# Graph update with residual and layer norm: c2 added by VectorE, the last scaling done by ScalarE

**Profile.** One profiled execution on the slowest core, in us unless ns is written; L12 is line 12 of the kernel. 1 busy time (PEld: TensorE's weight loads), 2 busy tenths in 40 slices (PEclk: granted clock), 3 DMA queues, 4 the chain that ended last, 5 costly groups with the idle time before them and its releaser, 6 DMA issues.

```text
span 1161.5 us, 27882 instructions
## 1 busy us (share of the span) xinstructions
PE 1097.6 (94%) x6730; PEld 839.7 (72%) x6730; DVE 1003.6 (86%) x3410; ACT 580.3 (50%) x1275; POOL 766.0 (66%) x795
## 2 busy tenths in 40 slices
PE   1779999999999999999999999999999999999982
PEld 1457777777777777777777777777777777777762
DVE  5548988989999989999999999998999999999884
ACT  0145555555555555555555555555555555555531
POOL 6777777777777776776776766766766767764000
PEclk9899999999999999999999999999999999999997
DMA  6259988988888888888888888888888888888661
GB/s 177 69 140 258 256 244 263 262 242 264 253 245 262 247 251 257 245 248 259 248 244 251 257 251 249 253 254 245 254 258 239 256 258 244 254 255 241 190 174 58
DMA packets 276445, 272.23 MB, mean 234 GB/s; under 512 B 35325, under 2 KB 201239, under 8 KB 276415
## 3 DMA queue, kind: packets, MB, share of 16 engines
q1 hardware_dynamic: 197469, 194.17, 58.0%
q0 software_dynamic: 25088, 51.43, 15.2%
q10 hardware_dynamic: 53858, 26.29, 8.1%
HBM read 194.28 MB, written 77.48 MB: 234 GB/s over the span
## 4 chain that ended last, share of the span: by engine, by line
PE 91%; DVE 4%; ACT 1%; DMA 1%; issue 1%; POOL 1%; SPq 0%; ACTq 0%; DVEq 0%; POOLq 0%
PE pZn L639 15%; PE pHn L626 14%; PE pHn L623 14%; PE pM L607 8%; PE pAU L616 7%; PE pXdH L601 7%; PE pXdH L603 7%; PE pXn L595 7%; PE pZn L637 4%; PE pXs L586 4%; PE pXdH L586 4%; DVE stats L995 1%; DMA xd<-in_x_dram,gi 1%; DVE on L1010 1%; DVE on L991 1%
## 5 line engine op out<-in xcount | busy, mean ns | idle before, releaser
L440 POOL DMA_INDIRECT xs<-in_x_dram,gi x392 | 387.4, 988 | 177.1 <-issue 113.9
L440 POOL DMA_INDIRECT xd<-in_x_dram,gi x392 | 374.1, 954 | 119.6 <-issue 115.6
L626 PEld LDWEIGHTS pHn<-lm,agw 128*128 128x128 f32 x1568 | 205.9, 192 | 93.7 <-issue 93.7
L1010 DVE TENSOR_SCALAR on<-on,mv,rstd 128x128 f32<-128x128 f32 x784 | 221.0, 363 | 7.1
L639 PEld LDWEIGHTS pZn<-u,hn 128*128 128x128 f32 x1568 | 206.0, 192 | 7.2
L707 ACT ACTIVATE h<-h,b1c 128x512 f32<-128x512 f32 x98 | 70.8, 722 | 278.3 <-DVE h L959 278.3
L626 PE MATMUL pHn<-lm,agw 128*128 128x128 f32 x1568 | 206.6, 275 | 0.0
L639 PE MATMUL pZn<-u,hn 128*128 128x128 f32 x1568 | 206.6, 275 | 0.0
L623 PE MATMUL pHn<-xnT,u1a 128*128 128x512 f32 x392 | 200.6, 594 | 0.0
L991 DVE TENSOR_TENSOR on<-pZn,xn 128x512 f32<-128x512 f32 x196 | 135.1, 689 | 52.6 <-PE pZn L639 41.9
L731 ACT ACTIVATE hn<-pHn,c1c 128x512 f32<-128x512 f32 x196 | 134.8, 688 | 87.0 <-PE pHn L626 83.7
(11 more groups left out here) (104 smaller groups left out, 1139.9 us busy)
## 6 DMA issues: line engine op xcount, KB each, us to landing
agw<-agu_d SPq DMA_DIRECT2D x784, 64.5 KB
xn<-in_x_dram SPq DMA_DIRECT2D x98, 512.0 KB
out_dram<-on SPq DMA_DIRECT2D x97, 512.0 KB
agu_d<-agu ACTq DMA_DIRECT2D x98, 258.0 KB
wb<-ws_d SPq DMA_DIRECT2D x98, 256.0 KB
mk<-mask_d SPq DMA_DIRECT2D x98, 128.0 KB
xs<-in_x_dram,gi POOLq DMA_INDIRECT x392
xd<-in_x_dram,gi POOLq DMA_INDIRECT x392
```

The source lines that it names most:

```text
L440: pool.indirect_dma_start(rows[:, u, j, :], None, x[:, :], bass.IndirectOffsetOnAxis(ap=gi[:, u, k, j:j + 1], axis=0)).then_inc(gathered[u ...
L626: last = nc.tensor.matmul(pHn[:, :].rearrange("p (g j q) -> p j g q", j=G, q=P // G)[:, j], agw[:, u, b * G + j, 0:D], lm[:, b * G + j, :] ...
L1010: last = nc.vector.tensor_scalar(z[:, g, :], z[:, g, :], mv[:, b, g, 0:1], rstd[:, b, g:g + 1], ALU.subtract, ALU.mult)
```

**Old kernel.**

| what | value |
|---|---|
| median of 3 runs | 1162.82 us (1160.92 to 1163.43) |
| the profiled execution's own time, and its span | 1163.21 us, 1161.5 us |
| PE busy | 1097.6 us, 94% |
| DVE busy | 1003.6 us, 86% |
| POOL busy (GpSimd) | 766.0 us, 66% |
| ACT busy | 580.3 us, 50% |
| granted TensorE clock, mean | 0.99 |
| DMA share and rate, 300 to 700 us | 0.87, 251 GB/s |
| ACT's root on 128x4 (L735), mean of one, 200 to 1000 us | 284 ns |

**Task.**

```python
# x (100000, 128) f32; src, dst (50000,) int32, dst sorted; w = edge_weight (50000,)
def _L0_gnn_ref(h, w, src, dst, W1, b1, W2, b2, U1, c1, U2, c2):
    n = h.shape[0]
    msg_in = jnp.concatenate([h[src], h[dst], w[:, None]], axis=1)
    msg = jax.nn.relu(msg_in @ W1 + b1) @ W2 + b2
    agg = jax.ops.segment_max(msg, dst, num_segments=n)
    deg = jax.ops.segment_sum(jnp.ones((dst.shape[0],), jnp.int32), dst, num_segments=n)
    agg = jnp.where((deg > 0)[:, None], agg, jnp.zeros((), h.dtype))
    upd_in = jnp.concatenate([h, agg], axis=1)
    return jax.nn.relu(upd_in @ U1 + c1) @ U2 + c2
x = _layernorm(x + _L0_gnn_ref(x, edge_weight, src, dst, W1, b1, W2, b2, U1, c1, U2, c2), axis=-1)
# _layernorm: (x - mean) / sqrt(var + 1e-5)
```

**Modification.** The prologue for c2 (its three parts, the matrix of ones, the trip through DRAM) and the matmul of L637 are gone. A transfer puts c2 in all 128 partitions (`c2b`). DVE adds it to `xn` into `on` in two halves (`shift_rows`) at the end of the iteration before the node part, and the residual sum adds `pZn` to that. The scaling (x - mean) * rstd becomes rstd * x + offset: DVE computes the offset (`scales`), and ACT does the four 128-column scalings of each half (`normalise`), those of half 1 in the next iteration between its first node ReLU and the share rows, those of half 0 at the end of the iteration. The index copies into `gi` go from the beginning of an iteration to its end, ahead of that scaling.

```diff
@@ sync @@
-            sp.dma_start(row2[0:1, :], c2.rearrange("(a d) -> a d", a=1)).then_inc(rows_in, 16)
+            sp.dma_start(c2b[:, :], c2.rearrange("(a d) -> a d", a=1).broadcast_to([P, D])).then_inc(c2_in, 16)
...
-            sp.wait_ge(zeroed, 1)
-            sp.wait_ge(parts_ok, 1)
-            sp.dma_start(part_d.rearrange("(o c) d -> o (c d)", o=1),
-                         part2[0:1].rearrange("p c d -> p (c d)")).then_inc(parts_out, 16)
-            sp.wait_ge(parts_out, 16)
-            sp.dma_start(c23[0:3, :].rearrange("c (g d) -> c g d", g=G),
-                         part_d.rearrange("c (a d) -> c a d", a=1).broadcast_to([3, G, D])).then_inc(parts_in, 16)
@@ tensor @@
-                nc.tensor.matmul(pZn[b][:, :], ones[:, :], c23[:, :], start=True, stop=False)
                 for j in range(G):
                     last = nc.tensor.matmul(pZn[b][:, j * P:(j + 1) * P], hn[:, b, j * P:(j + 1) * P], u2[:, :],
-                                            start=False, stop=(j == G - 1))
+                                            start=True, stop=True)
...
-            pe.wait_ge(parts_in, 16)
@@ scalar @@
+            def normalise(i, u, b):
+                act.wait_ge(offset_ok, 2 * (R * i + u) + b + 1)
+                for g in range(G):
+                    z = on[:, u, b * G + g, :]
+                    last = nc.scalar.activation(z, z, ACT.Identity, bias=offset[:, b, g:g + 1],
+                                                scale=rstd[:, b, g:g + 1])
+                last.then_inc(norm_ok, 1)
+
             def iteration(i, u):
...
-                if real(*at(i, u, R)):
-                    gather_rows(*at(i, u, R))
                 if real(i, u):
                     edge_relu(i, u)
                 if real(*node_past):
@@
                 if real(*node):
                     node_rows_T(*node, 1)
                     node_relu(*node, 0)
+                if real(*node_past):
+                    normalise(*node_past, 1)
                 if real(*edge_past):
...
                 if real(*node_next):
                     node_rows_T(*node_next, 0)
+                if real(*at(i, u, R + 1)):
+                    gather_rows(*at(i, u, R + 1))
+                if real(*node):
+                    normalise(*node, 0)
 
             edge_rows_T(0, 0)
+            gather_rows(1, 0)
@@ vector @@
+            def shift_rows(i, u, b):
+
+                dve.wait_ge(xn_in[u], 16 * (i + 1))
+                if b == 0 and reused(i):
+                    dve.wait_ge(on_out[u], 16 * i)
+                half = slice(b * G, (b + 1) * G)
+                nc.vector.tensor_tensor(on[:, u, half, :], xn[:, u, half, :],
+                                        c2b[:, :].rearrange("p (a d) -> p a d", a=1).broadcast_to([P, G, D]), ALU.add
+                                        ).then_inc(shifted, 1)
+
             def residual(i, u, b):
...
-                if b == 0 and reused(i):
-                    dve.wait_ge(on_out[u], 16 * i)
+                dve.wait_ge(shifted, n + 1)
                 nc.vector.tensor_tensor(z, pZn[b][:, :].rearrange("p (g d) -> p g d", g=G),
-                                        xn[:, u, b * G:(b + 1) * G, :], ALU.add).then_inc(added, 1)
+                                        z, ALU.add).then_inc(added, 1)
...
-            def normalise(i, u, b):
+            def scales(i, u, b):
...
                 nc.vector.reciprocal(rstd[:, b, :], std[:, b, :]).then_inc(rstd_ok, 1)
                 dve.wait_ge(rstd_ok, n + 1)
-                for g in range(G):
-                    last = nc.vector.tensor_scalar(z[:, g, :], z[:, g, :], mv[:, b, g, 0:1], rstd[:, b, g:g + 1],
-                                                   ALU.subtract, ALU.mult)
-                last.then_inc(norm_ok, 1)
+                nc.vector.scalar_tensor_tensor(out=offset[:, b, :], in0=mv[:, b, :, 0], scalar=-1.0,
+                                               in1=rstd[:, b, :], op0=ALU.mult, op1=ALU.mult).then_inc(offset_ok, 1)
 
             def iteration(i, u):
...
                 if real(*node):
-                    normalise(*node, 0)
+                    scales(*node, 0)
                     residual(*node, 1)
...
                 if real(*node):
-                    normalise(*node, 1)
+                    scales(*node, 1)
+                if real(*node_next):
+                    shift_rows(*node_next, 0)
+                    shift_rows(*node_next, 1)
```

More of the change, by code:

```diff
@@ L54, in build @@
         ws_d = nc.dram_tensor("ws_d", (EP,), f32).ap()
-        part_d = nc.dram_tensor("part_d", (3, D), bf16).ap()
         src_d, dst_d = (nc.dram_tensor(n, (E, 1), i32).ap() for n in ("src_d", "dst_d"))
@@ L65, in build @@
         ident = sb("ident", [P, P])
-        row2 = sb("row2", [1, D])
-        part2 = sb("part2", [1, 3, D], bf16)
         w1w = sb("w1w", [P, 1])
-        c23 = sb("c23", [P, G * D], bf16)
-        ones = sb("ones", [P, P], bf16)
+        c2b = sb("c2b", [P, D])
         ints = sb("ints", [P, 3, CH, P], i32)
@@ L139, in build @@
         rstd = sb("rstd", [P, 2, G])
+        offset = sb("offset", [P, 2, G])
         late_i = sb("late_i", [P, 1], i32)
@@ L159, in build @@
         consts_ok = sem("consts_ok")
-        zeroed = sem("zeroed")
         ident_ok = sem("ident_ok")
         weights_in = sem("weights_in")
-        rows_in = sem("rows_in")
+        c2_in = sem("c2_in")
         dst_in = sem("dst_in")
@@ L170, in build @@
         scratch_ok = sem("scratch_ok")
-        parts_ok = sem("parts_ok")
-        parts_out = sem("parts_out")
-        parts_in = sem("parts_in")
         scratch_out = sem("scratch_out")
@@ L200, in build @@
         lm_ok = sem("lm_ok")
+        shifted = sem("shifted")
         added = sem("added")
@@ L205, in build @@
         rstd_ok = sem("rstd_ok")
+        offset_ok = sem("offset_ok")
         norm_ok = sem("norm_ok")
@@ L397, in _ @@
             pool.memset(ident[:, :], 0.0).then_inc(ident_ok, 1)
-            pool.memset(c23[:, :], 0.0).then_inc(zeroed, 1)
             pool.wait_ge(ident_ok, 1)
@@ L766, in _ @@
             root(*at(0, 0, STEPS - 1), 1)
+            normalise(*at(0, 0, STEPS - 1), 1)
             act.wait_ge(flag_ok, 2)
@@ L804, in _ @@
             nc.vector.memset(tally[:, 1:2], 1.0)
[L805 to L813, removed]
+            nc.vector.memset(mask0[:, :], NEG).then_inc(consts_ok, 1)
             dve.wait_ge(dst_in, 16 * 6)
@@ L888, in _ @@
             table(2, ends_t[:, 1, :], pXdH)
[L889 to L892, removed]
             link(nc.vector.scalar_tensor_tensor(out=ldf[:, :], in0=flat[1], scalar=float(-SKIP), in1=lastf[:, :],
@@ L1001, in residual @@
                 last.then_inc(var_ok, 1)
-            def normalise(i, u, b):
-                z = on[:, u, b * G:(b + 1) * G, :]
+            def scales(i, u, b):
                 n = 2 * (R * i + u) + b
@@ L1031, in iteration @@
                 if real(*node):
-                    normalise(*node, 1)
+                    scales(*node, 1)
+                if real(*node_next):
+                    shift_rows(*node_next, 0)
+                    shift_rows(*node_next, 1)
             locate()
             dve.wait_ge(weights_in, 16 * NW)
+            dve.wait_ge(c2_in, 16)
             weigh(0, 0)
```

**Estimate beforehand.** The prediction took TensorE to bound the loop: removing 196 c2 matmuls at 0.21 us saves 41 us, written as 1162.8 - 41 = 1121.5 us, with a range from 1115 to 1137 us.

**After the run.** Run time went down by 3.5%.

| | us |
|---|---|
| kernel before, 4 runs | 1162.41 (1160.92 to 1163.43) |
| changed kernel, 4 runs | 1121.23 (1119.70 to 1122.78) |
| ratio, with its 95% interval | 0.9647 (0.9627 to 0.9666) |
| span of the profiled execution | 1118.1, granted clock 0.99 |

The kernel became 41 us faster. The page of the changed kernel, parts 1 and 4; the chain answers to the earlier trace rows.

What follows compares the result with a forecast made beforehand.

Steps and rivals of the forecast that it cites:

- The slot of the matmul: On TensorE, each removed c2 matmul frees 0.21 us, the distance to the next matmul's start, not its 0.38 us record.
- That all of it lies on the path: TensorE's loop: all 196 x 0.21 = 41 us shorten the time; an iteration falls to some 10.55 us.
- VectorE's work an iteration: VectorE loses eight scalings, about 2.2 us together, gets two additions and two tiny operations, and stays below 10.55 us.
- The additions of c2: On VectorE, two additions an iteration near 0.695 us each, priced by a 512-column operation.
- the forecast 0.4 us: On VectorE, additions ahead of the running maximum delay it about 0.4 us, previously spent waiting for TensorE.
- I forecast 8.7 us an iteration: ScalarE's busy time grows from 5.9 to about 8.7 us an iteration, with eight scalings at 0.3 to 0.38 us each.
- The second ReLU: On ScalarE, it should still end just before TensorE wants it, with a few tenths of a us to spare.
- The strongest way to the other side: Scalings at 0.688 us bring ScalarE above 11.4 us an iteration, time about 1,210 us; slower overall had chance 0.04.
- The forecast that GpSimd keeps up: GpSimd needs some 10.3 us for eight gathers with issue gaps; its 57.5 us of index waits in 73 iterations shrinks.

**Why the prediction was right, and which step behind it was not.**

**The main cause.** The kernel got 41 us faster because TensorE, which bounds it, lost the c2 matmul: with that matmul alone put back (fed with zeros) the changed kernel took 1158.4 us against 1121.2. But the matmul's time can be had only because the scaling of half 0 left VectorE: the kernel before with the matmul alone taken out took 1142.2 us, half of the gain; with the scaling of half 0 on ScalarE as well it took 1118.2 us, and with that of half 1 instead 1143.7 us.

**The slot of the matmul.** I took the distance of 0.21 us to the next matmul, not the record's 0.38 us, and 196 of them as 41 us. The run with the matmul put back gives 0.204 us each and 37 us in all. The Trainium skill, page "TensorE: Matmul & The Clock Gate", section "Back-to-back issue gap", states about 216 ns for an isolated matmul of 512 columns at full clock, and about 131 ns for one in a sustained stream of weight loads and matmuls. The trace's 0.21 us, for one bf16 matmul between f32 ones, agrees with the first and not with the second.

**That all of it lies on the path.** It does in the changed kernel, whose iteration fell from 10.99 to 10.54 us (10.55 was forecast). The rest of the change without the matmul's removal is worth 4.6 us (1158.4 us with the matmul put back, against 1163.0 for the kernel before, timed together), which the prediction did not have; the 37 and the 4.6 make up the 41. So it is luck that the total came out within a microsecond: the slot was 4 us too large in sum, and a term of 4.6 us was missing. (The last subtraction was also 0.3 us off: 1162.8 less 41 is 1121.8, not 1121.5.) No run isolates the 4.6 us, but the traces place them. With the matmul in both kernels, the group ahead of the message matmul starts 0.907 us before it in the kernel before and 0.891 us with the matmul put back in the changed one, and the share 0.903 and 0.873 us behind it; all other distances are the same. That is 0.046 us an iteration, or 4.5 us in 98, at the matmul that waits for the edge ReLU: the loop described under VectorE touched the kernel before already.

**VectorE.** This is the step that was right in its number and wrong in its reason. I summed VectorE's work an iteration, found it below 10.55 us, and concluded that VectorE would not hold up the kernel. The sum was right: in the changed kernel it is 84% busy and TensorE hardly waits for it. But the sum is not what decides. With the matmul alone out, I expected 1121 to 1127 us by the same reasoning and measured 1142.2. What holds that kernel is a loop of waits through three engines: the first update (pZn of half 0) on TensorE, VectorE's work from the first residual sum to the edge sum, ScalarE's edge ReLU, TensorE's messages (pM) and share (pAU, the part of the node ReLU's input that comes from the running maximum), and the first update again. In one iteration it takes 10.62 us where TensorE's own work takes 10.54. The kernel without the matmul was then run with the scaling of one half on ScalarE, once half 0 and once half 1. VectorE is busy for 916.8 and 917.5 us in these two, and they stand 25.5 us apart (1118.2 and 1143.7). The 1.1 us of half 0's scaling are in the loop; those of half 1 run beside TensorE's messages. Not all of the 1.1 us could be used: with half 0 moved VectorE waits 0.6 us an iteration for TensorE's second update (pZn of half 1).

The loop is not equally long each time. With the matmul alone out the distances between message matmuls follow a pattern that returns every four iterations, about 10.65, 10.65, 10.77 and 10.92 us (mean 10.76; the 10.62 us above is among the shortest). In the longer ones VectorE takes longer from the first residual sum to the edge sum, 6.26 to 6.32 us against 6.17. Why it does so every four iterations stays open. One distance of 73 is 11.94 us; in it VectorE waited 1.20 us for the share rows that a DMA brings.

Whether half 1's scaling had to move too, once VectorE adds c2, was not run. An estimate says yes: VectorE is busy for 9.6 us an iteration in the changed kernel (941.9 over 98), and with 1.1 us more it would need 10.7, above 10.54.

The Trainium skill, page "Perfetto Trace Analysis", section "Identifying the Most-Contended Engine", says to optimise the engine of the highest occupancy first (and to judge TensorE by other measures than its busy time). By VectorE's occupancy the two kernels with one half moved are alike, and here the place in the loop decided. The Trainium skill, page "Perfetto Trace Analysis", section "Optimization Strategy", on following the gaps of the engine in question back to the semaphore that it waits on, is what found the wait for the edge ReLU.

**The additions of c2.** Forecast near 0.695 us each, measured 0.687 us. They delayed the running maximum, by less than the forecast 0.4 us. From the message matmul to it are 1.53 us in the iteration shown of the changed kernel (605.32 less 603.79), and 1.35 us in this one of the kernel before:

```profile
605.85 1.07 PE L607 MATMUL pM<-h,w 128*128 128x512 f32 x2
...
607.20 1.27 DVE L968 TENSOR_TENSOR_SCAN agg<-mk,agg,pM 128x512 f32<-128x512 bf16 x1
```

On average over 200 to 1000 us it is 1.63 us against 1.32, so 0.3 us later. VectorE no longer waits for the first update of TensorE (0.5 us an iteration before). Without the scaling's move these additions would cost: with the scaling back on VectorE the kernel took 1216.4 us.

**ScalarE.** I forecast 8.7 us an iteration and a scaling at 0.3 to 0.38 us; it was 8.9 us (871.3 over 98). Four scalings take 1.65 us, 0.41 us each, though one record is 0.49 us long: they overlap. By the growth of ScalarE's busy time (291 us over 98 iterations of eight) a scaling cost 0.37 us, within the estimate. The Trainium skill, page "ScalarE: Activation LUTs", section "What ACT_TABLE_LOAD costs", prices an activation at 186 ns, about 93 ns for each per-partition operand and 0.833 ns a column, with neighbours overlapping by 93 ns; an estimate from that page is 479 ns for one of these, which has two such operands, and 1.64 us for four. The trace has 490 ns and 1.65 us. The second ReLU ends 0.31 us before TensorE begins on its result, as forecast ("a few tenths"). The strongest way to the other side, scalings at 0.688 us, did not come.

**GpSimd and the index copies.** The forecast that GpSimd keeps up held, but it needed 10.51 us for a round (600.24 to 610.75 in the timeline of the changed kernel), with nothing but issue gaps between its gathers, not 10.3. That is within 0.03 us of the iteration of 10.54. Seven of the eight gathers of this round took 0.94 to 0.97 us and one 1.43; what stretched it was not traced, and whether GpSimd would bound a still shorter iteration was not run. The new place of the copies does nothing: put back at the iteration's start they gave 1122.8 us.

**What to carry to other kernels.**

Busy time below the iteration time does not mean that an engine has room: follow the waits once round the loop, and add up what lies between an operation and the same operation one iteration later. When a bounding engine gets shorter, the loop next in length takes over; relief counts only for operations that lie in that loop. So of two equal pieces of VectorE's work, the scalings of the two halves, one was worth 24 us when it moved to ScalarE (1142.2 to 1118.2) and the other nothing (1143.7). Price a matmul by the distance to the next start, and test a combined change by its parts: 21 us for the matmul's removal alone and 5 us for the rest alone made 41 us together.

**What the runs showed of the hardware.**

In the profiled execution of the changed kernel with the scaling put back on VectorE, TensorE's granted clock was 0.95 between 200 and 1000 us, where the kernel before and the changed one have 1.00. That this kernel's work lowers the clock is not shown: the mean over that execution was 0.94, and in the other three of the same kernel it was 0.99. Nor did it cost time: 1216.9 us, against 1215.1 to 1216.8 us. The stretch in that execution, and in the changed kernel (us, PE, PEld, DVE, ACT and POOL busy, PEclk, DMA share, GB/s):

```profile
200.00:1000.00 800.00, 766.65 (x4573) 572.37 (x4573) 762.46 (x2500) 408.57 (x901) 595.43 (x562) 0.95 0.84 240
```

```profile
200.00:1000.00 800.00, 799.55 (x5015) 613.94 (x5014) 710.67 (x2280) 672.61 (x1595) 614.37 (x609) 1.00 0.91 262
```

From the start of the f32 matmul of xnT (128x512) to the start of the next group are 0.90 us at the clock of 0.95, and 0.86 us at 1.00. The lower clock thus shows in TensorE's own work, but VectorE, 73% of the chain, sets the time. TensorE idled for 33 of 800 us, ahead of the message matmul (two waits for the edge ReLU, 46.7 us for its weights and 33.4 us for itself, partly the same time). I had not counted on these waits when I gave this kernel's time beforehand.
